# The second edge layer with its weights stationary: a graph network's edge stage on one core

### What does this kernel compute?

```python
h = jnp.maximum(_layernorm(x, axis=-1), 0.0)
# h: (6250, 128), rbf: (200000, 64), hidden 128, all fp32
w = jax.nn.silu(rbf @ We1 + be1) @ We2 + be2
m = w * (h[src] @ Wlin)
agg = jax.ops.segment_sum(m, dst, num_segments=h.shape[0])
out = jax.nn.silu(agg @ Wn1 + bn1) @ Wn2 + bn2
x = x + h + out
```

### What was edited?

The second layer is turned round. We2 is the stationary operand, and the 512 activations of half a group move past it, so the result has features on partitions and edges along the row. ScalarE takes it out of the bank `pf` with an Identity activation that adds be2 as a column, into a new buffer `wt` in memory that held other data in an earlier stage. TensorE then turns it in four blocks of 128 into the bank `pb`, from which VectorE makes the messages as before. The bias matmul, its bf16 parts and their set-up on VectorE are gone. The order on TensorE and ScalarE is new.

```diff
-        be2_rows = sb("be2_rows", [PARTS, F], fp32)
...
-        be2_parts = sb("be2_parts", [PARTS, 4, F], bf16)
+        be2_col = sb("be2_col", [P, 1], fp32)
...
+        wt = part(shared1, 8 * F, 8 * P).rearrange("p (h e) -> p h e", h=2)
...
-            def edge_act(g):
+            def turned_in(g):
                 act.wait_ge(ea_turned, g + 1)
                 act.wait_ge(hid_mm, g * 2)
                 act.activation(ea_t[:, :], pd[:, :], ACT.Copy).then_inc(ea_out, 1)
+
+            def hidden(g, h):
+                act.wait_ge(hid_mm, g * 2 + (h + 1))
+                act.wait_ge(wt_mm, g * 2 + h)
+                act.activation(act_t[:, h, :], pa[:, h, :], ACT.Silu, bias=be1_col[:, :]).then_inc(hid_act, 1)
+
+            def weights_out(g, h):
+                act.wait_ge(wt_mm, g * 2 + (h + 3))
+                act.wait_ge(w_mm, g * 2 + (h + 1))
+                act.activation(wt[:, h, :], pf[:, :], ACT.Identity, bias=be2_col[:, :]).then_inc(wt_out, 1)
...
+            first_idx(lin)
+            turned_in(0)
+            hidden(0, 0)
+            hidden(0, 1)
+            turned_in(1)
+
+            def edge_act(g, turn=True):
                 for h in range(2):
-                    act.wait_ge(hid_mm, g * 2 + (h + 1))
-                    if not isinstance(g, int) or g > 0:
-                        act.wait_ge(w_mm, g * 2 + (h - 1))
-                    act.activation(act_t[:, h, :], pa[:, h, :], ACT.Silu, bias=be1_col[:, :]).then_inc(hid_act, 1)
-
-            first_idx(lin)
-            edge_act(0)
+                    weights_out(g, h)
+                    hidden(g + 1, h)
+                if turn:
+                    turned_in(g + 2)
+
             with act.Fori(0, ITERS - 1) as it:
                 for s in range(RING):
-                    edge_act(it * RING + (s + 1))
+                    edge_act(it * RING + s)
                     after_gather(lin, it, s)
...
-            step(dve.tensor_copy(be2_hi[:, :], be2_rows[:, :]))
...
-            for i in range(4):
-                dve.tensor_copy(be2_parts[:, i, :], be2_res[:, :]).then_inc(consts, 1)
...
-            def layer2(g):
-                for h in range(2):
-                    if not isinstance(g, int) or g > 0:
-                        pe.wait_ge(msg_ready, g * 2 + (h - 1))
-                        pe.sem_inc(passed, 1)
-                    pe.matmul(pb[:, h, :], ones3[:, :], be2_parts[:, :, :].rearrange("p i f -> p (i f)"),
-                              start=True, stop=False)
-                    pe.wait_ge(hid_act, g * 2 + (h + 1))
-                    for i in range(4):
-                        last = pe.matmul(pb[:, h, i * F:(i + 1) * F], act_t[:, h, i * P:(i + 1) * P], we2_sb[:, :],
-                                         start=False, stop=(i == 3))
-                    last.then_inc(w_mm, 1)
+            def layer2(g, h):
+                pe.wait_ge(hid_act, g * 2 + (h + 1))
+                pe.sem_inc(passed, 1)
+                pe.wait_ge(wt_out, g * 2 + (h + 1))
+                pe.matmul(pf[:, :], we2_sb[:, :], act_t[:, h, :], start=True, stop=True).then_inc(wt_mm, 1)
+
+            def weights_turn(g, h):
+                if not isinstance(g, int) or g > 0:
+                    pe.wait_ge(msg_ready, g * 2 + (h - 1))
+                    pe.sem_inc(passed, 1)
+                pe.wait_ge(wt_out, g * 2 + (h + 2))
+                for i in range(4):
+                    last = pe.transpose(pb[:, h, i * F:(i + 1) * F], wt[:, h, i * P:(i + 1) * P], ident[:, :])
+                last.then_inc(w_mm, 1)
...
+            def group_step(g, turns, turn_slot, sums_slot, follows=True):
+                layer2(g, 0)
+                if follows:
+                    layer1(g + 1)
+                layer2(g, 1)
+                weights_turn(g, 0)
+                if turns is not None:
+                    turn_ea(g + 2, turns, turn_slot)
+                weights_turn(g, 1)
+                if sums_slot is not None:
+                    group_sums(g - 1, sums_slot)
...
-                    layer2(g)
-                    layer1(g + 1)
-                    turn_ea(g + 2, it + ((s + 2) // RING + 1), (s + 2) % RING)
-                    group_sums(g - 1, s - 1)
+                    group_step(it * RING + s, it + ((s + 2) // RING + 1), (s + 2) % RING, s - 1)
```

More of the change, by code:

```diff
@@ L77, in gnn_kernel @@
         eps_col = sb("eps_col", [P, 1], fp32)
-        ones3 = sb("ones3", [PARTS, P], bf16)
         zeros_b = sb("zeros_b", [P, P], bf16)
@@ L243, in gnn_kernel @@
         pool_consts = sem("pool_consts")
-        consts = sem("consts")
         dve_done = sem("dve_done")
@@ L320, in gnn_kernel @@
         w_mm = sem("w_mm")
+        wt_mm = sem("wt_mm")
+        wt_out = sem("wt_out")
         msg_ready = sem("msg_ready")
@@ L327, in gnn_kernel @@
         N_W = 17
-        N_POOL = 13
+        N_POOL = 12
         block = ctx.enter_context(nc.Block())
@@ L380, in _ @@
                      (b1_all[:, :], row(b1, P)), (b2_all[:, :], row(b2, P)), (bn2_all[:, :], row(bn2, P)),
-                     (be2_rows[:, :], row(be2, PARTS))]
+                     (be2_col[:, :], be2.rearrange("(p a) -> p a", a=1))]
             assert len(loads) == N_W - 3
@@ L464, in _ @@
             pool.memset(ident[:, :], 0.0).then_inc(pool_consts, 1)
-            pool.memset(ones3[:, :], 1.0).then_inc(pool_consts, 1)
             pool.memset(zeros_b[:, :], 0.0).then_inc(pool_consts, 1)
@@ L708, in edge_act @@
                 act.activation(ea_t[:, :], pd[:, :], ACT.Copy).then_inc(ea_out, 1)
-                for h in range(2):
-                    act.wait_ge(hid_mm, g * 2 + (h + 1))
-                    if not isinstance(g, int) or g > 0:
-                        act.wait_ge(w_mm, g * 2 + (h - 1))
-                    act.activation(act_t[:, h, :], pa[:, h, :], ACT.Silu, bias=be1_col[:, :]).then_inc(hid_act, 1)
-            first_idx(lin)
-            edge_act(0)
+            def hidden(g, h):
[6 more added lines that the diff above has]
+                act.activation(wt[:, h, :], pf[:, :], ACT.Identity, bias=be2_col[:, :]).then_inc(wt_out, 1)
+            act.sem_inc(wt_mm, 2)
+            act.sem_inc(wt_out, 1)
+            act.sem_inc(w_mm, 2)
+            first_idx(lin)
[4 more added lines that the diff above has]
+            def edge_act(g, turn=True):
+                for h in range(2):
+                    weights_out(g, h)
+                    hidden(g + 1, h)
+                if turn:
+                    turned_in(g + 2)
             with act.Fori(0, ITERS - 1) as it:
                 for s in range(RING):
-                    edge_act(it * RING + (s + 1))
+                    edge_act(it * RING + s)
                     after_gather(lin, it, s)
             for s in range(RING - 1):
-                edge_act((ITERS - 1) * RING + s + 1)
+                edge_act((ITERS - 1) * RING + s, turn=s < RING - 2)
+            for h in range(2):
+                weights_out(G - 1, h)
             def mlp_turned(k, n):
@@ L1101, in messages @@
                 for h in range(2):
-                    dve.wait_ge(w_mm, g * 2 + (h + 1))
+                    dve.wait_ge(w_mm, g * 2 + (h + 3))
                     dve.tensor_tensor(msgs[s % 2][:, h, :, :], pb[:, h, :].rearrange("p (i f) -> p i f", f=F),
@@ L1457, in _ @@
             turn_ea(1, 1, 1)
-            layer2(0)
-            layer1(1)
-            turn_ea(2, 1, 2)
+            def group_step(g, turns, turn_slot, sums_slot, follows=True):
[9 more added lines that the diff above has]
+                    group_sums(g - 1, sums_slot)
+            group_step(0, 1, 2, None)
             with pe.Fori(0, ITERS - 1) as it:
                 for s in range(1, RING + 1):
-                    g = it * RING + s
-                    layer2(g)
-                    layer1(g + 1)
-                    turn_ea(g + 2, it + ((s + 2) // RING + 1), (s + 2) % RING)
-                    group_sums(g - 1, s - 1)
+                    group_step(it * RING + s, it + ((s + 2) // RING + 1), (s + 2) % RING, s - 1)
             for s in range(1, RING):
                 g = (ITERS - 1) * RING + s
[L1471 to L1477, removed]
+                ahead = g + 2 < G
+                group_step(g, (ITERS + (1 if g + 2 == G - 1 else 0)) if ahead else None, (g + 2) % RING if ahead else None, s - 1,
+                           follows=g + 1 < G)
             group_sums(G - 1, RING - 1)
```

### Where does the old version spend its time?

One profiled execution on the slowest core, in us unless ns is written; L12 is line 12 of the kernel. 1 busy time (PEld: TensorE's weight loads), 2 busy tenths in 40 slices (PEclk: granted clock), 3 DMA queues, 4 the chain that ended last, 5 costly groups with the idle time before them and its releaser, 6 DMA issues.

```text
span 4345.4 us, 72614 instructions
## 1 busy us (share of the span) xinstructions
PE 3154.4 (73%) x20697; PEld 2319.2 (53%) x20698; DVE 2236.3 (51%) x5097; ACT 939.8 (22%) x2068; POOL 1494.1 (34%) x1601
## 2 busy tenths in 40 slices
PE   6979999999969846656656666666665666655567
PEld 5623567777769834444444444444454444444455
DVE  8999999999964423333333333333333333333333
ACT  4111344556521111111111111111111111111112
POOL 0000000000000065555555555555555455444452
PEclk8989999999989967777767777877787767777788
DMA  1000112222259722222222222222222122211221
GB/s 50 0 0 31 60 75 90 105 105 120 105 206 348 258 60 56 63 57 56 59 53 60 59 57 54 59 58 56 54 62 60 46 55 53 51 48 49 50 56 45
DMA packets 278864, 324.83 MB, mean 75 GB/s; under 512 B 231023, under 2 KB 238344, under 8 KB 266142
## 3 DMA queue, kind: packets, MB, share of 16 engines
q1 hardware_dynamic: 227518, 217.13, 15.1%
q0 software_dynamic: 51168, 106.07, 9.3%
HBM read 238.00 MB, written 85.09 MB: 74 GB/s over the span
## 4 chain that ended last, share of the span: by engine, by line
PE 44%; another core or an unknown queue 33%; DVE 12%; issue 7%; DVEq 2%; ACT 1%; DMA 0%; ACTq 0%; SPq 0%; POOL 0%; POOLq 0%
PE pc L1448 9%; PE pb L1271 7%; PE pa L1271 7%; DVE shared L1112 5%; PE pc L1265 5%; PE pd L1265 4%; PE pb L1430 4%; PE pd L1229 2%; DVE shared L1104 2%; DVE dl_f L1111 1%; PE pa L1419 1%; PE pf L1231 1%; PE pb L1426 1%; PE pb L1356 1%
## 5 line engine op out<-in xcount | busy, mean ns | idle before, releaser
L481 POOL DMA_INDIRECT shared<-lin_table,idx x1568 | 1479.2, 943 | 1276.6 <-ACT idx L588 486.0
L1448 PE MATMUL pc<-shared 128*128 128x128 f32 x3904 | 672.7, 340 | 736.2 <-DVE shared L1112 591.9
L1448 PEld LDWEIGHTS pc<-shared 128*128 128x128 f32 x3904 | 624.3, 249 | 783.5 <-DVE shared L1112 633.8
L1130 DVE TENSOR_TENSOR agg<-agg,pc 128x128 f32 x244 | 70.0, 287 | 1558.7 <-remote 1209.0
L713 ACT ACTIVATE shared<-pa,be_col 128x512 f32<-128x512 f32 x392 | 253.6, 684 | 2301.4 <-remote 1327.7
L1430 PE MATMUL pb<-we_sb,shared 128*128 128x128 f32 x3136 | 533.2, 314 | 178.6 <-ACT shared L713 94.2
L1430 PEld LDWEIGHTS pb<-we_sb,shared 128*128 128x128 f32 x3136 | 443.3, 215 | 288.2 <-issue 171.3
L1112 DVE TENSOR_TENSOR shared<-pe_iota,dl_f 128x1024 f32<-128x1024 f32 x440 | 538.6, 1224 | 15.1
L510 POOL DMA_DIRECT2D lin_table<-c x12 | 9.2, 770 | 1498.4 <-issue 1309.9
L947 DVE TENSOR_SCALAR shared<-col_h,shared 128x784 bf16<-128x784 f16 x1092 | 402.6, 416 | 5.0 <-issue 4.5
L1104 DVE TENSOR_TENSOR shared<-pb,shared 128x512 f32<-128x512 f32 x392 | 255.3, 682 | 226.3 <-remote 204.8
(11 more groups left out here) (228 smaller groups left out, 3295.5 us busy)
## 6 DMA issues: line engine op xcount, KB each, us to landing
adjacency<-shared SPq DMA_DIRECT2D x49, 1568.0 KB, 5.6
shared<-adjacency SPq DMA_DIRECT2D x49, 1568.0 KB, 8.8
shared<-in_edge_attr_dram SPq DMA_DIRECT2D x195, 256.0 KB
shared<-lin_table,idx POOLq DMA_INDIRECT x1568
lin_table<-c POOLq DMA_DIRECT2D x12, 256.0 KB, 7.1
out_dram<-xr SPq DMA_DIRECT2D x12, 256.0 KB
shared<-in_dst_dram SPq DMA_DIRECT2D x1, 512.0 KB
shared<-in_src_dram SPq DMA_DIRECT2D x1, 512.0 KB
```

The source lines that it names most:

```text
L481: pool.indirect_dma_start(out=dest(s, j), out_offset=None, in_=table, in_offset=bass.IndirectOffsetOnAxis(ap=idx[:, s, j:j + 1], axis=0)). ...
L1448: last = pe.matmul(pc[:, 0:F], hot_f[:, 2 * i + h, :], msgs[s % 2][:, h, i, :], start=(h == 0 and i == 0), stop=(h == 1 and i == 3))
```

### What were the times without the change?

| | before |
|---|---|
| time, median of three | 3527.79 us (3526.68 to 3528.75) |
| profiled execution, span | 4345.4 us |
| TensorE busy (matmul), share of the span | 3154.4 us, 73% |
| VectorE | 2236.3 us, 51% |
| GpSimd | 1494.1 us, 34% |
| ScalarE | 939.8 us, 22% |
| mean granted TensorE clock, whole span | 0.818 |
| chain that ended last: TensorE | 44% |
| chain that ended last: another core or an unknown queue | 33% |

### What happened to the run time?

The kernel needs nearly the same time, 0.19% less.

The kernel after takes 3521.06 us (median of 17, 3518.93 to 3523.28), the kernel before 3527.15 in the same comparison: ratio 0.9981, 95% interval 0.9975 to 0.9988. That is 6.1 us between the medians, 0.19% by the ratio, faster.

The account below looks back on a forecast made before the run. The prediction took GpSimd's gather issue as the bound: 1520 us ahead, 1960 us of gathers and 71.7 us after make 3552 us, 0.7% above the timed 3527.79. It forecast 3525 us, range 3480 to 3540.

Parts of the forecast that it names:

- The forecast of next to no change: Whole kernel: no change is likeliest, 3525 us; chance 0.62 of staying within 0.2%.
- The bound: Edge stage: GpSimd issues 1568 gathers back to back, one every 1.25 us, 1960 us in all.
- The price of the new product: Second layer on TensorE: one product of 512 columns costs 0.57 us, half of the first layer's 1.13.
- The saving on TensorE: Edge stage, off the critical path: the new second layer takes 0.6 us per group from TensorE.
- The set-up: Ahead of the edge stage: eleven small VectorE operations fewer save an estimated 2 us.
- The faster one: Edge stage: TensorE at lowered clock paces some groups; 0.6 to 0.9 us on 196 groups give 3350 to 3410 us; chance 0.25.
- The slower one: Edge stage: index copies wait on ScalarE behind two evacuations, 1.2 us for one gather group in four, 3585 us; chance 0.13.

### Why was the prediction right?

The measured outcome has one main cause on each side. The second layer counted for nothing because the issue of the gathers on GpSimd sets the pace of the edge stage; and the 6.1 us that were gained came from the set-up that fell away ahead of that stage. With the set-up alone put back the kernel took 3527.03 us, 1.0006 of the kernel before (0.9997 to 1.0015). The forecast of next to no change was right because the bound was. What it said of TensorE behind that bound was wrong, and the time could not show it.

- **The bound: right.** The prediction took 1568 gathers at 1.25 us back to back as the bound, on a profile that was 818 us longer than the time. Undisturbed profiles of both show it: 1957.8 us from the first gather to the last in the kernel after and 1959.9 in the kernel before, with 0.3 and 1.2 us of waiting for other engines' work. With half the gathers the kernel before fell from 3528 to 3015 us. The prediction's sum came out at 3552, above the timed 3527.79, because it took the 71.7 us from the last gather to the end from the long execution; they are 46.6.
- **The price of the new product: wrong.** The prediction priced a product of 512 columns at 0.57 us, as half of the first layer's 1.13. The first layer's two products have 64 rows each, on different halves of the partitions, and they overlap: in the kernel after two of their four instructions of some 0.65 us start together at 2509.06 us and two at 2509.59, 1.06 us for all. The second layer's product has 128 rows; its two instructions start 0.53 us apart and take the same 1.06 us. The Trainium skill ("TensorE: Matmul & The Clock Gate", Part 3) says that with fewer than 128 rows most of the array "sits idle", and that several such products can run "concurrently in the same array". The trace agrees, with two products in 1.06 us beside one in 1.06. (The "eight products of 128 columns" that the prediction counts in the old layer's 1.16 us are four products of two instructions each; the time is right.)
- **The saving on TensorE: wrong in sign.** The "0.6 us per group" that the change was to take from TensorE would have been worth 120 us if TensorE had been the bound. Run with half the gathers, where TensorE is the bound, the new order took 3179 us and the old one 3015, and TensorE's busy time rose from 2781.6 to 2830.0 us at the same mean clock. Per group the second layer takes 2.93 us (2.46 by the prediction's prices) against 2.82 before, and ahead of the sums TensorE stands idle for 0.58 us. That it can no longer run ahead, because the last transposes wait for ScalarE just before the sums, fits the rows but was only argued.
- **The set-up: right in place, too small.** An estimated 2 us was 6.1. In the trace the eleven VectorE operations take 2.7 us. The rest lies in the adjacency stage, whose code is the same: 868.1 us between its first and last store without the set-up, 871.6 to 872.2 with it. Eighteen memsets of one element in its place brought 871.8 us and a time of 3526.95 us; the buffers alone brought 868.1 us and 3521.8. So it is the number of instructions ahead, not where the data lies. How the 6.1 us divide exactly stays open: with the memsets the first gather started 3.9 us ahead of the kernel before, but the time was 0.9999 of that kernel's (0.9990 to 1.0008), an interval too wide to see the set-up's own part.
- **The two rivals: did not come.** The faster one had TensorE set the pace of part of the groups; in the kernel before GpSimd waited 1.2 us for other engines in 1568 gathers, so there was nothing to win; and where TensorE is the bound the new order loses, as the run with half the gathers shows. The slower one feared that the index copies, behind two more evacuations on ScalarE, hold back the gathers. ScalarE's busy time did rise, from 958 to 1208 us, and GpSimd did not wait for an index.

### What carries over to other kernels?

Look for the engine that never waits for another, not for the busiest one: in the edge stage of the kernel after GpSimd was busy for 1475 of 1950 us and TensorE for 1479, and only GpSimd, busy for 42% of the whole span, set the pace. A product's price is taken from a row of the same shape, rows of the contraction included, since two narrow ones can share the time of one. And before an order is called better off the critical path, halve the bound and time both: here a saving on paper turned out to be a loss of 164 us.

### What did the runs show of the hardware?

Instruction placement: eighteen instructions more on VectorE, 0.27 us of work, lengthened a later, unchanged stage of 868 us by 3.7 us. Sixteen new pauses of VectorE there each ended 1.73 to 1.95 us after a packet of the instruction queue had started, and all five profiles with eighteen instructions ahead have such pauses, none of the three without them. The Trainium skill ("Runtime: NRT & Kernel Launch", Instruction fetch mechanics) says that instructions are refilled in blocks of 16 KiB, which is 256 of them, and that a taken branch out of the loaded window has to wait for a fetch. The trace agrees in that such transfers go on all through this looping stage, 140 packets in 840 us, though of 8 KB each. That the loop's pauses are waits for them fits the fixed distance; no run moved a fetch alone, so the cause is likely but not shown.

The granted clock: the windows of the edge stage, of the kernel before (its undisturbed profile) and of the kernel after (length, busy time of PE, PEld, DVE, ACT and POOL, clock, DMA share, GB/s).

```profile
1520.00:3470.00 1950.00, 1549.41 (x8918) 1166.41 (x8917) 925.03 (x1498) 389.41 (x779) 1474.67 (x1560) 0.85 0.31 78
```

```profile
1520.00:3470.00 1950.00, 1479.36 (x7749) 973.06 (x7748) 934.97 (x1503) 633.74 (x1161) 1474.60 (x1561) 0.91 0.32 78
```

The mean granted clock, between the levels of 1.2 and 2.4 GHz, rose from 0.85 to 0.91. It moved nothing, since the gathers took the same time. The 70 us less of TensorE's busy time are no saving: busy time multiplied by the clock, an estimate from these rows, went up from 1317 to 1346 us. Why the clock rose is not shown.
